# Half of a depthwise convolution as TensorE products with diagonals, in a two-layer decoder kernel

**Profiler page.** How to read it: one execution, slowest core, us unless ns; L and a number is a source line. 1 busy time by engine, 2 the same in 40 slices (tenths; PEclk the granted TensorE clock), 3 DMA queues, 4 the chain that set the end, 5 groups by cost and what they waited for, 6 DMA issues and landing times.

```text
span 211.1 us, 3445 instructions; the slowest of 8 cores (208.3 to 211.1 us)
## 1 busy us (share of the span) xinstructions
PE 187.6 (89%) x1263; PEld 143.1 (68%) x1263; DVE 150.0 (71%) x237; ACT 135.9 (64%) x326; POOL 106.8 (51%) x107
## 2 busy tenths in 40 slices
PE   8577997999897999999999998899889899879783
PEld 5365664897796888897887775666565678446551
DVE  3259459999989599999999647963795535683501
ACT  3383689994799999999959224254486233675061
POOL 1500049999999759999999902300233020080310
PEclk9889999999999699999999999999999999999998
DMA  5480299999330003000000000000000000000001
GB/s 121 97 234 0 43 253 301 358 339 317 119 108 5 0 0 118 36 0 3 0 0 3 0 0 0 2 3 0 0 3 2 0 0 3 0 0 0 3 0 50
DMA packets 2802, 13.30 MB, mean 63 GB/s; under 512 B 330, under 2 KB 994, under 8 KB 2530
## 3 DMA queue, kind: packets, MB, share of 16 engines
q1 hardware_dynamic: 2786, 13.09, 20.6%
HBM read 12.80 MB, written 0.29 MB: 62 GB/s over the span
## 4 chain that ended last, share of the span: by engine, by line
PE 38%; POOL 21%; DVE 14%; ACT 13%; issue 9%; DMA 3%; SPq 0%; DVEq 0%; POOLq 0%; ACTq 0%
POOL ro_region L432 13%; POOL inject L420 6%; DMA inproj_sb<-inproj_dram 3%; ACT soft_region L616 3%; PE ps L1191 3%; PE ps L971 2%; PE ps L952 2%; DVE xc_region L1395 2%; PE ps L842 2%; PE ps L1261 2%; ACT delta_region L672 2%; PE ps L1308 2%; PE ps L1053 2%; PE ps L826 2%; DVE x_sb L1535 2%
## 5 line engine op out<-in xcount | busy, mean ns | idle before, releaser
L432 POOL TENSOR_TENSOR ro_region<-state,b_region 128x1024 f32<-128x1024 f32 x20 | 47.2, 2372 | 1.8 <-PE ps L971 1.4
L616 ACT ACTIVATE soft_region<-delta_region,a_neg 128x255 f32<-128x255 f32 x96 | 40.5, 500 | 0.7 <-DVE soft_region L1401 0.7
L1439 DVE TENSOR_TENSOR_SCAN state<-soft_region,ps 128x1024 f32<-128x1024 f32 x16 | 36.0, 2274 | 2.6 <-issue 1.5
L952 PE MATMUL ps<-head_sb,inject 128*128 128x128 f32 x256 | 34.4, 277 | 2.6 <-DVE state L1439 2.0
L971 PE MATMUL ps<-head_sb,ro_region 128*128 128x128 f32 x256 | 34.4, 279 | 0.2 <-POOL ro_region L432 0.2
L952 PEld LDWEIGHTS ps<-head_sb,inject 128*128 128x128 f32 x256 | 29.0, 142 | 7.7 <-issue 4.9
L971 PEld LDWEIGHTS ps<-head_sb,ro_region 128*128 128x128 f32 x256 | 29.3, 144 | 3.2 <-issue 1.7
L420 POOL TENSOR_SCALAR inject<-inproj_sb,bt 128x512 f32<-128x512 f32 x34 | 23.1, 692 | 0.1
L1439 DVE TENSOR_TENSOR_SCAN soft_region<-soft_region,ps 128x1024 f32<-128x1024 f32 x8 | 18.1, 2264 | 1.4 <-ACT b_region L616 1.4
L1439 DVE TENSOR_TENSOR_SCAN state<-b_region,ps 128x1024 f32<-128x1024 f32 (+1 forms) x9 | 18.4, 2039 | 0.8 <-PE ps L952 0.7
L547 ACT ACTIVATE inject<-inproj_sb,bt 128x512 f32<-128x512 f32 x28 | 18.6, 715 | 0.0
(11 more groups left out here) (266 smaller groups left out, 347.9 us busy)
## 6 DMA issues: line engine op xcount, KB each, us to landing
layers_sb<-layers_dram SPq DMA_DIRECT2D x1, 4072.0 KB, 30.1
context_sb<-context_dram SPq DMA_DIRECT2D x1, 2517.0 KB, 18.8
b_region<-c_scratch SPq DMA_DIRECT2D x2, 768.0 KB, 7.7
inproj_sb<-inproj_dram SPq DMA_DIRECT2D x2, 512.0 KB, 6.2
b_region<-c_scratch SPq DMA_DIRECT2D x2, 512.0 KB, 6.2
proj_sb<-proj_dram SPq DMA_DIRECT2D x2, 256.0 KB, 4.3
b_region<-c_scratch SPq DMA_DIRECT2D x2, 256.0 KB, 4.6
rows<-rows_dram SPq DMA_DIRECT2D x1, 512.0 KB, 30.7
```

What stands on the lines that cost most here:

```text
L432: pool.tensor_tensor(chunks(readout[:, step % RO, :]), chunks(state[step % HBUF]), c_rows[:, n:n + 1, :].broadcast_to([P, CH, SEQ]), ALU.m ...
L616: last = act.activation(chunks(decay[step % DBUF])[:, c, lo:hi], chunks(delta[d])[:, c, lo:hi], ACT.Exp, scale=a_neg[:, d, at:at + 1])
L952: last = pe.transpose(INJECT[step % 2][:, c * SEQ + t * P:c * SEQ + (t + 1) * P], inject[:, step % INJ, t * DIN + c * P:t * DIN + (c + 1) ...
L1439: dve.tensor_tensor_scan(state[step % HBUF][:, lo:hi][:, way], decay[step % DBUF][:, lo:hi][:, way], INJECT[step % 2][:, lo:hi][:, way], 0 ...
```

**Starting point.**

| | us |
|---|---|
| median of 3 runs | 214.79 (213.13 to 214.99) |
| the profiled execution, time | 213.14 |
| the profiled execution, span of the slowest core | 211.1 |
| spans of the eight cores | 208.3 to 211.1 |
| granted clock of the eight cores (share of full) | 0.974 to 0.992 |
| PE busy | 187.6 (89%) |
| DVE busy | 150.0 (71%) |
| ACT busy | 135.9 (64%) |
| POOL busy | 106.8 (51%) |

**Computes.**

```python
def mamba_inner(xz, conv_w, conv_b, x_proj_w, dt_proj_w, dt_proj_b, A_log, D):
    x, z = split(xz)                                   # 512 channels, 256 tokens
    x = silu(causal_conv(x, conv_w) + conv_b)          # depthwise, 4 taps
    x_dbl = x_proj_w @ x                               # 96 rows: 64 of dt, 16 of B, 16 of C
    delta = softplus(dt_proj_w @ x_dbl[:64] + dt_proj_b)
    # h = exp(delta A) h + delta B x; y = C h, token by token, for 16 states
    ...
    return (y + x * D) * silu(z)

xz = in_proj_w @ layernorm(x)                          # 256 -> 2 x 512
out = out_proj_w @ (mamba_inner(xz, forward weights)
                    + reversed(mamba_inner(reversed(xz), backward weights))) / 2
x = x + out
# then: cross-attention, ternary FFN, latent attention, cross-attention, low-rank FFN,
# each with a layernorm ahead and a residual sum behind
```

**Patch.** Chunks 2 and 3 of the convolution leave VectorE. ScalarE copies them from PSUM into a padded buffer, GpSimd builds 16 diagonal matrices from their taps (identity times tap), TensorE sums four products for each chunk and direction in a bank of its own, and ScalarE's SiLU reads that bank with the bias. The x projections of both directions stand in a row, with banks of their own, then both delta projections; VectorE saves both x projections. The warm products between the taps go; four come at the start and two behind the transposes. The wait for the first taps inside the input projection goes.

```diff
+CONV_PE = 2
+        before_scan = carve(state_region, (("tap_diag", (P, 2 * CONV_PE * TAPS, P)), ("xz_pad", (P, CONV_PE, ROW))))
+        CONV = [BK[0], BK[1], BK[7], BK[4]]
+        XDBL = [BK[6], BK[2]]
 @@ GpSimd
+            pool.memset(xz_pad[:, :, 0:PAD], 0.0).then_inc(s["consts"], 1)
+            pool.memset(xz_pad[:, :, PAD + SEQ:ROW], 0.0).then_inc(s["consts"], 1)
             pool.wait_ge(s["head_in"], 16)
             pool.wait_ge(s["m_normed"], T)
+            for d in range(2):
+                for i in range(CONV_PE):
+                    at, taps = (d * CONV_PE + i) * TAPS, C_CONVW + TAPS * (CH - CONV_PE + i)
+                    pool.tensor_tensor(tap_diag[:, at:at + TAPS, :], ident.unsqueeze(1).broadcast_to([P, TAPS, P]),
+                                       cols[:, d, taps:taps + TAPS].unsqueeze(2).broadcast_to([P, TAPS, P]), ALU.mult).then_inc(s["diag_ready"], 1)
 @@ ScalarE
             def conv_silu(d, c):
-                act.wait_ge(s["conv_sum"], d * CH + c + 1)
-                act.activation(xc[d][:, c, :], xc[d][:, c, :], ACT.Silu).then_inc(s["xc_ready"], 1)
+                i = c - (CH - CONV_PE)
+                if i < 0:
+                    act.wait_ge(s["conv_sum"], d * (CH - CONV_PE) + c + 1)
+                    act.activation(xc[d][:, c, :], xc[d][:, c, :], ACT.Silu).then_inc(s["xc_ready"], 1)
+                else:
+                    act.wait_ge(s["conv_mm"], d * CONV_PE + i + 1)
+                    act.activation(xc[d][:, c, :], CONV[d * CONV_PE + i][:, 0:SEQ], ACT.Silu,
+                                   bias=cols[:, d, C_CONVB + c:C_CONVB + c + 1]).then_inc(s["xc_ready"], 1)
             for c in range(CH):
                 act.wait_ge(s["inproj_mm"], c + 1)
-                conv_first(0, c)
-                conv_first(1, c)
-            for c in range(CH):
-                conv_silu(0, c)
-            act.wait_ge(s["xproj_mm"], 1)
-            act.activation(xdbl[0:XD, 0, :], BK[6][0:XD, 0:SEQ], ACT.Copy).then_inc(s["xdbl_saved"], 1)
-            for c in range(CH):
-                conv_silu(1, c)
+                if c < CH - CONV_PE:
+                    conv_first(0, c)
+                    conv_first(1, c)
+                else:
+                    i = c - (CH - CONV_PE)
+                    if i == 0:
+                        act.wait_ge(s["consts"], 6)
+                    act.activation(xz_pad[:, i, PAD:PAD + SEQ], xpad[c][:, PAD:PAD + SEQ], ACT.Copy).then_inc(s["xz_saved"], 1)
+            for d in range(2):
+                for c in range(CH):
+                    conv_silu(d, c)
 @@ TensorE
-            keep_warm(22, BK[6])
+            keep_warm(26, BK[6])
...
+            keep_warm(2, BK[0])
             pe.wait_ge(s["in_x_in"], 16)
...
             for m in range(CH):
-                if m == 2:
-                    pe.wait_ge(s["conv_first"], 2)
                 for c in range(2):
                     last = pe.matmul(xpad[m][:, PAD:PAD + SEQ], in_x[:, c, m * P:(m + 1) * P], norm_t[:, c, :], start=c == 0, stop=c == 1)
                 last.then_inc(s["inproj_mm"], 1)
-            for sums, n in ((1, 6), (2, 6), (3, 6)):
-                pe.wait_ge(s["conv_sum"], sums)
-                keep_warm(n, BK[6])
+            for d in range(2):
+                for i in range(CONV_PE):
+                    pe.wait_ge(s["xz_saved"], i + 1)
+                    pe.wait_ge(s["diag_ready"], d * CONV_PE + i + 1)
+                    for k in range(TAPS):
+                        at = PAD * 2 - k if d else k
+                        last = pe.matmul(CONV[d * CONV_PE + i][:, 0:SEQ], tap_diag[:, (d * CONV_PE + i) * TAPS + k, :], xz_pad[:, i, at:at + SEQ],
+                                         start=k == 0, stop=k == TAPS - 1)
+                    last.then_inc(s["conv_mm"], 1)
             pe.wait_ge(s["proj_in_0"], 32)
             x_proj(0)
+            pe.wait_ge(s["proj_in_1"], 32)
+            x_proj(1)
             pe.wait_ge(s["xdbl_saved"], 1)
             dt_products(0)
+            pe.wait_ge(s["xdbl_saved"], 2)
+            dt_products(1)
             b_turned(0)
-            for sums in (5, 7):
-                pe.wait_ge(s["conv_sum"], sums)
-                keep_warm(4, BK[6])
-            pe.wait_ge(s["proj_in_1"], 32)
-            x_proj(1)
-            pe.wait_ge(s["xdbl_saved"], 2)
-            pe.wait_ge(s["conv_sum"], 2 * CH)
-            dt_products(1)
 @@ VectorE
             conv(0, 0, 0)
-            conv(0, 2, 1)
-            conv(1, 0, 2)
-            conv(1, 2, 3)
+            conv(1, 0, 1)
             for k in range(DBUF):
                 strip(0, k)
-            bt_saved(0)
-            dve.wait_ge(s["xproj_mm"], 2)
-            dve.tensor_copy(xdbl[0:XD, 1, :], BK[6][0:XD, 0:SEQ]).then_inc(s["xdbl_saved"], 1)
+            for d in range(2):
+                dve.wait_ge(s["xproj_mm"], d + 1)
+                dve.tensor_copy(xdbl[0:XD, d, :], XDBL[d][0:XD, 0:SEQ]).then_inc(s["xdbl_saved"], 1)
             for h in range(2):
                 soft_times_x(h)
+            bt_saved(0)
```

More of the change, by code:

```diff
@@ L154 @@
     m_moments m_var m_rstd m_normed m_turned norm_t_saved
-    inproj_mm z_mm z_saved conv_first conv_step conv_sum xc_ready xproj_mm xdbl_saved
+    inproj_mm z_mm z_saved conv_first conv_step conv_sum xz_saved conv_mm xc_ready xproj_mm xdbl_saved
     bt_mm bt_saved du_turned du_t_saved dt_mm delta_ready du_ready strip
@@ L215, in decoder_kernel @@
         decay = [b_region[:, 3 * W:4 * W], *(soft_region[:, k * W:(k + 1) * W] for k in (0, 1, 4))]
+        before_scan = carve(state_region, (("tap_diag", (P, 2 * CONV_PE * TAPS, P)), ("xz_pad", (P, CONV_PE, ROW))))
+        tap_diag, xz_pad = before_scan["tap_diag"], before_scan["xz_pad"]
         ro_region = sb("ro_region", [P, RO * W])
@@ L510, in _ @@
             act.preload_act_table(ACT.Silu)
-            act.wait_ge(s["pads"], 2 * CH + 1)
+            act.wait_ge(s["pads"], 2 * (CH - CONV_PE) + 1)
             def conv_first(d, c):
@@ L817, in _ @@
                 last.then_inc(s["m_turned"], 1)
+            keep_warm(2, BK[0])
             pe.wait_ge(s["in_x_in"], 16)
             pe.wait_ge(s["norm_t_saved"], 2)
-            pe.wait_ge(s["pads"], 2 * CH + 1)
+            pe.wait_ge(s["pads"], 2 * (CH - CONV_PE) + 1)
             for m in range(CH):
-                if m == 2:
-                    pe.wait_ge(s["conv_first"], 2)
                 for c in range(2):
@@ L827, in _ @@
                 last.then_inc(s["inproj_mm"], 1)
-            for sums, n in ((1, 6), (2, 6), (3, 6)):
-                pe.wait_ge(s["conv_sum"], sums)
-                keep_warm(n, BK[6])
+            for d in range(2):
[7 more added lines that the diff above has]
+                    last.then_inc(s["conv_mm"], 1)
             def x_proj(d):
                 if d:
-                    pe.wait_ge(s["xdbl_saved"], d)
+                    pe.wait_ge(s["conv_sum"], 2 * (CH - CONV_PE))
                 for c in range(CH):
                     pe.wait_ge(s["xc_ready"], d * CH + c + 1)
-                    last = pe.matmul(BK[6][0:XD, 0:SEQ], xp_w[:, d, c, :], xc[d][:, c, :], start=c == 0, stop=c == CH - 1)
+                    last = pe.matmul(XDBL[d][0:XD, 0:SEQ], xp_w[:, d, c, :], xc[d][:, c, :], start=c == 0, stop=c == CH - 1)
                 last.then_inc(s["xproj_mm"], 1)
@@ L1021, in _ @@
                     y_begins()
-                    pe.wait_ge(s["diag_ready"], 2)
+                    pe.wait_ge(s["diag_ready"], 2 * CONV_PE + 2)
                 if step >= LAG:
@@ L1363, in _ @@
             dve.memset(xdbl[ONES_ROW:ONES_ROW + 1, :, :], 1.0).then_inc(s["pads"], 1)
-            for c in range(CH):
+            for c in range(CH - CONV_PE):
                 dve.memset(xpad[c][:, 0:PAD], 0.0).then_inc(s["pads"], 1)
```

**Forecast.** It took TensorE's path before the first scan as the bound: input projection done at 12.1 plus 14.7 us turns du at 26.8, 1.1 us earlier. With nothing behind changed, that gave 213.7 us, range 211.6 to 215.6.

**Effect.** The kernel now needs 7.8% more time.

| | before | changed |
|---|---|---|
| median, us | 213.64 (211.91 to 214.99, 5 runs) | 229.95 (229.4 to 231.33, 5 runs) |
| ratio | | 1.078, interval 1.070 to 1.086 |
| profiled execution, us | 213.14 | 229.4 |
| spans of the cores in it, us | 208.3 to 211.1 | 226.5 to 227.6 |
| granted clock of the cores in it | 0.974 to 0.992 | 0.854 to 0.863 |

The change makes the kernel 7.8% slower. The page of the changed kernel: its span, the busy time of the engines, TensorE's granted clock in 40 slices, the chain of waits by engine, and three of the costliest groups.

A forecast was written before the change was run, and what follows sets the result against it.

The forecast's parts named there:

- the warm products would keep the clock up over the input projection: Before the first scan: six additional warm products fill idle time, so the input projection ends near 12.1 us, not 14.0; 6 in 10.
- four groups of 1.74 us: TensorE before the first scan: 16 tap products, each the size of an x projection's, take 7.0 us.
- the path behind the input projection: TensorE, almost without a gap: taps 7.0, x projections 3.5, delta projections 4.0, turn of B 0.2, together 14.7 us.
- The scan then starts as much earlier or later, and nothing behind it changes: First scan onward: its start shifts with du's turn, 1.1 us earlier or, at low clock, 0.8 us later; the rest stays.
- The sum: Before the first scan: input projection's end at 12.1 plus 14.7 turns du at 26.8 us; at low clock 14.0 + 14.7 = 28.7.
- The strongest way to slower: At the scan: low clock, and rows of C and context land after VectorE and GpSimd want them; 216.5 us.
- the gain: Whole kernel: 1.1 us faster, from du turned 1.1 us earlier before the first scan.

**Why the prediction was wrong.**

The main cause: TensorE's granted clock falls to 0.81 at 12.0 to 13.4 us and stays there for 160 us, and what brings it down is that the input projection's eight float32 products run without a break. The change took out a small wait in the middle of them. With that wait alone put back (1.97 us of products, 0.32 us idle, 1.99 us of products) the kernel took 214.26 us beside 214.3 before, and 2 of 40 pairs of neighbouring cores were lowered (a mean clock under 0.94) in place of 17 of 20. On the same chip the kernel without the wait, and without GpSimd's builds of diagonals, had a lowered pair in nine of nine executions; with the wait it was one of ten. With that wait alone taken out of the kernel before, which had been given the six additional warm products, 7 of 10 executions took 226.8 to 232.0 us and three 212.2 to 212.4; with the wait in place, and the builds added, none of ten on that chip took over 213.0.

The missing break makes the fall likely and not certain. That the projection also has to run at full clock is suggested and not shown: without the six warm products, which bring it there, 5 of 20 pairs were lowered. No run used fewer than eight cores.

Point by point:

- That the warm products would keep the clock up over the input projection, and end it near 12.1 us: right. It ended at 11.87 us at clock 1.00, where the kernel before had 0.57 and ended at 14.0.
- That the tap products take four groups of 1.74 us, and the path behind the input projection 14.7 us: at full clock the groups were right and the path 0.7 us too long. With the wait put back, the taps took 6.91 us, and du was turned 14.0 us behind the projection (11.86 and 25.85 us). In the changed kernel at 0.81 they took 8.09, the x projections 4.20 in place of 3.5, the delta projections 4.20 in place of 4.0, and du was turned at 28.62 us where 26.8 was forecast.
- "The scan then starts as much earlier or later, and nothing behind it changes": this is the step that failed. The sum knew only the levels 0.5 and 1.00 of the clock, within the first 14 us, and took 1.00 for granted behind. Behind the projection the clock went to 0.81, and the scan's transposes, untouched, went from 277 and 279 to 309 and 307 ns, and TensorE from 38% to 81% of the chain that ends last. Within the kernel as changed, cores that kept their clock had spans of 208.0 to 214.9 us (mean of six 211.4), lowered ones 224.6 to 229.5 (mean 227.0). That difference of 15.6 us is the fall's price, beside 16.3 between the medians. The change's own cost is small: with the wait put back, the cores that kept their clock took 210.3 us on average, where those of the kernel before, on the same chip, took 209.5.
- The strongest way to slower, a late context: it exists, and it was tied to the wrong condition. I had it with a low clock. At full clock, with the wait put back, VectorE waited 0.3 to 2.5 us for the context on the eight cores, because the first x projection now stands behind all taps: it was saved 8.6 us before the first scan began (20.97 and 29.59 us), where with the taps left on VectorE it was saved 11.0 us before (18.55 and 29.58), and the context leaves only after that. It fits the gain that is missing, 1.7 us against the warm products alone, though no run took it out by itself; it does not make 16 us.
- Where the gain would have come from: from the clock over the input projection, not from the taps. With the six warm products alone the kernel took 212.55 us (ratio 0.9935, 0.9891 to 0.9979), and the first scan began at 29.35 to 29.89 us on the eight cores. With the taps moved, the same warm products and the wait put back it began at 29.54 to 30.68. In the kernel before it began at 30.3 to 31.6 us on the six cores where the clock had fallen over the input projection and at 29.57 and 30.50 on the two where it had not. From the end of the input projection to the first scan it was 17.7 us with the taps moved (11.86 to 29.59, core 0) and 17.0 without (12.61 to 29.58): the 6.9 us of tap products on TensorE's own path take what VectorE's fewer taps free.

What adds to the fall, and what does not: without the tap products 16 of 16 pairs were lowered, with zeros through them 14 of 16, so it does not need them; in the first of these the clock fell while TensorE was idle, after the input projection. Without the additional warm products it was 5 of 20 on the same chip. Without GpSimd's builds it was 17 of 36, and with the convolution left on VectorE 9 of 40, which suggests that work on other engines beside the projection adds to it, but these runs were on other chips, so that is not shown. GpSimd's builds and warm products together, with the wait in place, lowered none of 40.

As far as these traces show, what ends it is time and not the work. Without the tap products a copy of a later layer stood 6.8 us earlier than in the changed kernel (166.15 and 172.91 us on core 3), and the clock came back at 173.0 and 172.8. On all 26 lowered cores of the four traces that show the fall, 0.81 held for 159.4 to 160.7 us. So the price is that of 160 us at 0.81, and not of the stretch that brought it.

Why an idle stretch of 0.3 us is enough is not settled. It is not the length of the dense run: with the wait put back, TensorE ran from 9.87 to 25.6 us without a gap at 1.00. A pause at another place or of another length was not tried. The fall follows a dense stretch of real float32 products, comes to two neighbouring cores within about 0.2 us of each other, each by its own trace, and spares other pairs in the same execution. That fits a limit on current, as the Trainium skill has it on the page "TensorE: Matmul & The Clock Gate", section "Seeing it yourself" (13/16 of the clock). By that page a whole die is taken down, and held while the load lasts; here it was single pairs of cores, for the same 160 us whatever ran, and the measurement decides. No run here measured a current.

**What to carry to other kernels.**

Before a change makes TensorE's work denser on all cores at once, look for the small waits that it takes out, and treat them as part of the change: one of 0.3 us was worth 15.6 us here. Read the granted clock by stretch and by core before any chain of waits: an 8 across the row of the clock, and untouched products that take a tenth longer, say more than the order of the work. Check it by the length of products that are alike: one core's clock read 1.00 over 8.5 to 12.5 us while its input projection took 6.28 us in place of 3.72, as its record began later. And where a kernel has a stretch at 0.5 of the clock, try the warm products alone first, and leave the small waits in place; here they were the whole gain, 0.65%.

**What the runs showed of the hardware.**

- TensorE's granted clock has a level of 0.81 beside 0.5 and 1.00. Once there it held for 159.4 to 160.7 us on each of 26 cores in four traces, whether the work stood 6.8 us earlier or not, and it ended with TensorE still busy. Most of that work by itself did not bring it: the same scan ran at 1.00, apart from short falls to 0.5, in every execution of the kernel before (mean clock of a core 0.959 or more in 45 of them). It can also be lowered for less: with the wait put back, one pair had 0.927 and 0.923 in an execution that has no trace.
- It came and went by pairs of neighbouring cores. In one execution with the builds left out, cores 2 and 3 were at 0.86 with spans of 225.9 and 227.4 us, and the other six at 0.98 to 1.00 with 208.5 to 211.9.
- It depended on chance: the kernel before with warm products and no wait inside the input projection ran at 212.2 us in three executions and at 226.8 to 232.0 in seven.
- The clock can come down while TensorE is idle: without the tap products it was 0.89 over 12.5 to 14.0 us on core 0, with TensorE busy for 0.05 of these 1.5 us.
